# Attention scores in 32-partition quarters: two head groups alternating on TensorE

## Chip, cores and metric

One core of one Trainium2 chip. The metric is the device time of one run in microseconds. The kernel before takes 2457.62 us, the median of three runs between 2456.78 and 2461.76. It is one program with an instruction stream for each engine, written by hand with explicit semaphores: TensorE (PE; PEld is its weight load), VectorE (DVE), ScalarE (ACT), GpSimd (POOL) and SyncE (SP), which issues most DMAs.

## The reference, cut to what matters

Eight batches of 56 queries (width 128) pass through four layers, each a cross-attention over the same 1500 context rows and a feed-forward part. The change touches the attention of layers 0 and 1: 16 heads of width 8, layer 1 with a mask over keys.

```python
Q = _split_heads(q @ Wq + bq); K = _split_heads(k @ Wk + bk); V = _split_heads(v @ Wv + bv)
scores = jnp.einsum('bhqd,bhkd->bhqk', Q, K)
weights = jax.nn.softmax(scores, axis=-1)
x = jnp.einsum('bhqk,bhkd->bhqd', weights, V)
# layer 1: the same with
scores = jnp.where(mask == 0, jnp.float32(NEG), scores / jnp.sqrt(jnp.float32(D_K)))
```

## The kernel before, in words

Layers 0, 1 and 3 share one scheme (`unit_pe`, `unit_act`, `unit_dve`). A unit is eight heads of one batch, so a layer has 16 units. The 1500 keys lie in 12 chunks of 125. `KTT` holds K transposed: 128 partitions (16 heads of 8) by keys. `QP` holds Q transposed, once for each head, with every partition outside that head set to 0 (by POOL, L384), so a product over all 128 partitions gives a head's scores alone. `score` (L606 to L611) makes a chunk's scores for eight heads, 125 keys by 8 x 56 = 448 columns, in one f32 product; the profile records an f32 product as two matmuls. In layer 1 a bf16 product (L608) of the mask `MM` and eight side-by-side identities `I8` goes into the same PSUM bank first.

The scores go through the four banks of `PS` in turn. ACT copies each bank to `ST` (`copy_out`, L1099) and so gives it back; `used` counts these copies, and PE waits on it before it takes a bank again (`bank`). DVE takes the maximum over the chunks in `ACC` (`chunk_max`: L1395 for the first of two accumulators, L1400 after that; L1406 joins the two). PE turns `ACC` (L617), DVE reduces it (L1420) and puts the result on a diagonal (L1412), PE spreads it over the partitions (L624), DVE subtracts it in three parts of four chunks (`shift`, L1428), and ACT takes the exponentials of these parts (L1104). PE then weighs the values in three bursts (`weigh`, L642): 17 value columns of a head pair as the stationary operand, on four column strips of the array. The results go out through L1118 and L658 to `output` on DVE, and for every second unit through L671 and L679 to L681 to `add` (L1468).

The order within a slot is written by hand, each engine in its own function `slot`: while unit u is shifted and exponentiated, PE makes the scores of unit u+1 and weighs those of unit u-1. PE's slot is: weigh part 0, turn the maxima, scores 0 and 1, spread, scores 2 and 3, weigh part 1, scores 4 to 7 (in every second unit the output projection between them), weigh part 2, scores 8 and 9, turn the sums, scores 10 and 11, then preparation for the next batch: its keys (`kt`, L595) in even units, its values (L601) in odd ones. Layer 0 also transposes the context in even units (`ct`, L591, copied by L1078), with DVE's statistics (L1368, L1371) in the middle of its maxima. POOL makes masks and identities at the start, ahead of the small weight loads (L375); SP issues the inputs.

Of the kernel before, what the change touches and what calls it, by code (L numbers as in the profile page):

```python
# [9 lines left out]
BF16 = mybir.dt.bfloat16  # L10
I32 = mybir.dt.int32
# [7 lines left out]
NK = 1500  # L19
# [67 lines left out]
MARKS = {0: 56, 1: 52, 3: 52}  # L87
# [27 lines left out]
def megakernel(nc, A, scratch, out):  # L115
    ctx = ExitStack()
    with ctx:
# [87 lines left out]
        MI = flat[0:NQ, 11 * D:11 * D + NK].bitcast(I32)  # L205
        MM = sb("MM", [128, NK], BF16)
        I8 = sb("I8", [128, UNIT], BF16)
# [123 lines left out]
        def _(pool):  # L331
# [14 lines left out]
            for layer in (0, 1, 3):  # L346
# [14 lines left out]
            link(pool.memset(I8[:, :], 0.0))  # L361
# [190 lines left out]
        def _(pe):  # L552
# [8 lines left out]
            def unit_pe(layer):  # L561
# [351 lines left out]
            pe.wait_ge(S("mask_made"), 1)  # L913
# [128 lines left out]
        def _(act):  # L1042
# [16 lines left out]
            def unit_act(layer):  # L1059
# [271 lines left out]
        def _(dve):  # L1331
# [25 lines left out]
            def unit_dve(layer):  # L1357
# [28 lines left out]
                def chunk_max(cnt, ring, c, vp, last):  # L1386

                    _, n = ring.next()
                    if c in (0, 2):
                        return  # L1390
# [12 lines left out]
                def join_max(vp, last):  # L1403
                    dve.wait_ge(chain, last[0])
                    dve.wait_ge(chain, last[1])
# [136 lines left out]
            def top_dve():  # L1542
# [95 lines left out]
                for j in range(3, PAIRS):  # L1638
# [12 lines left out]
            dve.wait_ge(S("mask_in"), 16)  # L1651
            dve.tensor_scalar(MM[0:NQ, :].rearrange("q (c p) -> q c p", c=CH),
                              MI[:, :].rearrange("q (p c) -> q c p", c=CH), 0.0, BELOW,
                              ALU.is_equal, ALU.mult).then_inc(S("mask_made"), 1)
# [106 lines left out]
```

## Time and profile before

| what | value |
|---|---|
| median of three runs | 2457.62 us |
| the profiled execution: its own time; its span | 2459.91 us; 2458.2 us |
| mean granted TensorE clock | 0.832 of full speed |
| layer 0, first to last DG instruction (52.66 to 355.71 us) | 303.05 us, 15 units |
| layer 1, the same (464.68 to 766.53 us) | 301.85 us, 15 units |

A layer's stretch is read between the first and the last of its diagonal instructions (DG, L1412): one unit apart in a steady slot, two units making a batch. "Busy" is the time in which an engine has an instruction in flight; matmuls overlap, so a busy PE need not be a PE at its peak. "Idle before" names what ended the wait. The granted clock is 1.00 at 2.4 GHz and 0.50 at 1.2 GHz; a mean in between is a mixture.

### The profile page before, as it was taken

The numbers are of one execution on the slowest core, as the hardware profiler recorded it, in microseconds if no ns is written. First come the engines' busy times: TensorE is split into PE (matmuls) and PEld (weight loads), VectorE is DVE, ScalarE is ACT, GpSimd is POOL, SyncE is SP. The second block draws the span as 40 slices with busy tenths as digits, with TensorE's granted clock in tenths as the row PEclk, the third lists the DMA queues.
The fourth block names the chain that finished last, engine by engine and source line by source line (L and its number), as shares of the span: only waits on it lengthen the run. The fifth ranks groups of instructions, "written<-read, shape, count | busy, mean of one in ns | idle before, by whom it ended". The sixth has DMA issues, their size and how long they took to land.

```text
span 2458.2 us, 30876 instructions
## 1 busy us (share of the span) xinstructions
PE 1968.0 (80%) x9904; PEld 1202.4 (49%) x9904; DVE 1796.6 (73%) x2890; ACT 1047.3 (43%) x1534; POOL 935.9 (38%) x382
## 2 busy tenths in 40 slices
PE   5888986799997958777878787777686788888887
PEld 3454545455554436555655555555534344344444
DVE  3877771577675369888989889899522888888872
ACT  4666651566664333433333333333324444434441
POOL 2000300000000036665666666666402656566552
PEclk9999995899997976877667776776577999999997
DMA  2101220000000020000000000000000000000000
GB/s 63 51 26 50 80 57 1 13 26 13 25 25 14 0 66 1 26 0 26 0 26 25 1 25 0 26 0 13 0 3 30 19 13 13 12 9 4 12 0 4
DMA packets 13283, 49.12 MB, mean 20 GB/s; under 512 B 2039, under 2 KB 4904, under 8 KB 13058
## 3 DMA queue, kind: packets, MB, share of 16 engines
q1 hardware_dynamic: 9730, 38.64, 4.7%
q0 software_dynamic: 3456, 9.37, 1.3%
q8 instruction: 38, 0.62, 0.1%
q14 instruction: 59, 0.48, 0.1%
HBM read 41.64 MB, written 6.37 MB: 20 GB/s over the span
## 4 chain that ended last, share of the span: by engine, by line
PE 45%; DVE 19%; issue 18%; POOL 9%; ACT 7%; DVEq 1%; DMA 0%; ACTq 0%; POOLq 0%
PE PS L609 13%; POOL ST L457 5%; DVE ST L1428 4%; POOL ST L461 3%; PE PO L818 3%; DVE m L1562 3%; PE PS L799 3%; DVE VV L1566 3%; DVE NAT L1377 2%; PE PS L968 2%; PE TR L624 2%; PE PS L595 2%; PE PS L601 2%; PE PM L956 2%; PE PO L637 2%
## 5 line engine op out<-in xcount | busy, mean ns | idle before, releaser
L609 PE MATMUL PS<-QP,KTT 128*125 128x448 f32 (+1 forms) x1184 | 529.7, 564 | 33.8 <-ACT ST L1099 32.5
L457 POOL TENSOR_SCALAR ST<-ST,limit 128x1500 f32<-128x1500 f32 x64 | 303.2, 4737 | 316.6 <-DVE limit L1603 275.3
L1104 ACT ACTIVATE ST<-ST 125x1792 f32<-125x1792 f32 x144 | 245.3, 1704 | 373.1 <-DVE ST L1428 370.7
L1562 DVE MAX8 m<-VV 128x8 f32<-128x750 f32 x384 | 347.2, 931 | 15.6
L1099 ACT ACTIVATE ST<-PS 125x448 f32<-125x448 f32 (+1 forms) x592 | 297.5, 549 | 127.1 <-PE PS L609 126.3
L818 PE MATMUL PO<-VV,ST 125*128 125x17 f32 x1536 | 276.4, 324 | 83.4 <-ACT ST L1214 83.4
L1400 DVE TENSOR_TENSOR ACC<-ACC,ST 125x448 f32<-125x448 f32 (+1 forms) x400 | 281.7, 743 | 80.0 <-ACT ST L1099 73.2
L1428 DVE TENSOR_TENSOR ST<-ST,TR 125x1792 f32<-125x1792 f32 x144 | 286.1, 2015 | 64.5 <-PE TR L624 64.5
L609 PEld LDWEIGHTS PS<-QP,KTT 128*125 128x125 f32 (+1 forms) x1184 | 218.1, 192 | 211.4 <-issue 151.4
L818 PEld LDWEIGHTS PO<-VV,ST 125*128 125x128 f32 x1536 | 273.5, 271 | 97.7 <-ACT ST L1214 97.7
L799 PE MATMUL PS<-KTT,QB 128*128 128x500 f32 x384 | 264.5, 846 | 18.1 <-ACT KTT L1180 12.8
L384 POOL TENSOR_TENSOR QP<-QT,hmask 128x896 f32<-128x896 f32 x16 | 29.7, 1860 | 630.2 <-PE PO L642 490.1
L1196 ACT ACTIVATE ST<-ST,nb 128x1500 f32<-128x1500 f32 x64 | 98.9, 1545 | 348.7 <-POOL ST L461 346.3
L1566 DVE MATCH_REPLACE8 VV<-m,VV 128x750 f32<-128x750 f32 x256 | 235.3, 922 | 0.0
L461 POOL TENSOR_TENSOR ST<-ST 128x1500 f32<-128x1500 f32 x64 | 227.1, 3548 | 17.9 <-POOL ST L457 17.9
L811 PE MATMUL TR<-ident,ST 128*125 128x128 f32 x768 | 146.9, 340 | 97.9 <-POOL ST L461 87.6
L811 PEld LDWEIGHTS TR<-ident,ST 128*125 128x125 f32 x768 | 126.1, 239 | 141.5 <-issue 141.5
L524 POOL TENSOR_TENSOR SUB<-SUB,ST 125x896 f32<-125x896 f32 x64 | 140.3, 2193 | 66.8 <-ACT ST L1107 44.6
L799 PEld LDWEIGHTS PS<-KTT,QB 128*128 128x128 f32 x384 | 101.3, 281 | 130.1 <-issue 123.3
L1579 DVE TENSOR_TENSOR VV<-ST 128x750 f32<-128x750 f32 x64 | 120.5, 1883 | 54.6 <-ACT ST L1184 37.1
L1214 ACT ACTIVATE ST<-TR 125x512 f32<-125x512 f32 x192 | 107.4, 595 | 120.2 <-PE TR L811 120.1
L1184 ACT ACTIVATE ST<-PS 128x1500 f32<-128x1500 f32 x64 | 90.2, 1410 | 42.0 <-PE PS L799 41.9
(304 smaller groups left out, 2534.0 us busy)
## 6 DMA issues: line engine op xcount, KB each, us to landing
NAT<-in_ctx SPq DMA_DIRECT2D x24, 750.0 KB
CT<-ctx_transposed SPq DMA_DIRECT2D x16, 750.0 KB, 4.4
ctx_transposed<-CT SPq DMA_DIRECT2D x8, 750.0 KB, 3.4
big<-in_L_ffn_W POOLq DMA_DIRECT2D x2, 2048.0 KB, 12.5
big<-in_L_ffn_We POOLq DMA_DIRECT2D x2, 1024.0 KB, 7.4
ST<-in_L_xattn_Wkv POOLq DMA_DIRECT2D x1, 1024.0 KB, 5.8
wo<-in_L_xattn_Wo POOLq DMA_DIRECT2D x1, 512.0 KB, 12.7
ST<-in_L_xattn_Wq POOLq DMA_DIRECT2D x1, 512.0 KB, 4.0
```

The lines of the kernel that those rows point to most:

```text
L457: pool.tensor_scalar(P[:, j % 2, :], SC[:, j % 2, :], limit[:, j % 2:j % 2 + 1], None, ALU.is_ge).then_inc(S("reached"), 1)
L461: pool.tensor_tensor(P[:, j % 2, :], P[:, j % 2, :], E[:, :], ALU.mult).then_inc(S("p_ready2"), 1)
L609: pe.matmul(o, KTT[:, par, c * CK:c * CK + size(c)], QP[:, par, half * UNIT:(half + 1) * UNIT], start=(layer != 1), stop=True).then_inc(ma ...
L799: mm = pe.matmul(PS[:, n, 0:500], QB[:, 2 * j:2 * j + 2, :], KT[:, n * 500:(n + 1) * 500], start=True, stop=True)
L811: mm = pe.transpose(TR[0:CK, i % 2, n * 128:(n + 1) * 128], P[:, j % 2, c * CK:(c + 1) * CK], ident[:, :])
L818: mm = pe.matmul(PO[:, j * VW:(j + 1) * VW], PT[0:CK, j % 2, c, :], VP[0:CK, 0, c, j, :], start=(c == 0), stop=(c == CH - 1))
L1099: act.activation(SU[0:size(c), vp, c, :], o[0:size(c), 0:UNIT], ACT.Copy).then_inc(used, 1)
L1104: ins = act.activation(w, w, ACT.Exp, scale=SCALES[layer])
L1400: last[a] = cnt.mark(dve.tensor_tensor(ACC[0:k, vp, a, :], ACC[0:k, vp, a, :], SU[0:k, vp, c, :], ALU.max))
L1428: ins = dve.tensor_tensor(w, w, TR[0:CK, 1, 0:UNIT].rearrange("p (a n) -> p a n", a=1) .to_broadcast([CK, 4, UNIT]), ALU.subtract)
L1562: return mark(dve.max(into[:, 8 * r:8 * r + 8], of))
L1566: return mark(dve.match_replace(out=of, in_to_replace=found[:, 8 * r:8 * r + 8], in_values=of, imm_value=LOWEST))
```

## The change

In layers 0 and 1, four heads fill exactly 32 partitions. `score` now works on two chunks at once (it returns for odd c) and takes two banks. For each of the two chunks it makes four heads' scores from these heads' 32 partitions alone, 224 columns wide, first for one quarter of the partitions into the first bank, then for the next quarter into the second. A bank thus holds four heads of two chunks, where it held eight heads of one. The mask needs its own copy on each quarter: 32 partitions hold 32 of the 56 queries, so it lies there in two parts, and two narrow mask products go ahead of each score product. ACT's copy has the same size and writes two pieces. DVE takes one maximum of 896 elements for two chunks with a single accumulator: five in place of ten. The mask comes in eight DMAs, its conversion on DVE takes two instructions of 128 partitions in place of one of 56, and POOL makes the identities by eight selections. Layer 3 is as before.

```diff
-MARKS = {0: 56, 1: 52, 3: 52}
+MARKS = {0: 36, 1: 32, 3: 52}
+RG = 32
+GW = 4 * NQ
...
-        MI = flat[0:NQ, 11 * D:11 * D + NK].bitcast(I32)
-        MM = sb("MM", [128, NK], BF16)
-        I8 = sb("I8", [128, UNIT], BF16)
+        MI = flat[:, 11 * D:11 * D + 2 * NK].bitcast(I32).rearrange("p (s n) -> p s n", s=2)
+        MM = sb("MM", [128, 2, NK], BF16)
+        I8 = sb("I8", [128, 2, GW], BF16)
...
-            sp.dma_start(MI[:, :], A["mask_1x1xSxS2_ik1"][0, 0, :, :]).then_inc(S("mask_in"), 16)
+            for g in range(4):
+                for part in range(2):
+                    sp.dma_start(MI[RG * g:RG * (g + 1), part, :],
+                                 A["mask_1x1xSxS2_ik1"][0, 0, (NQ - RG) * part:(NQ - RG) * part + RG, :])\
+                      .then_inc(S("mask_in"), 16)
...
-            link(pool.memset(MM[:, :], 0.0))
-            i8 = I8[:, :].rearrange("p (h q) -> p h q", q=NQ)
-            link(pool.affine_select(out=i8, in_=i8, compare_op=ALU.not_equal, fill=1.0,
-                                    base=0, pattern=[[0, 8], [-1, NQ]], channel_multiplier=1))
+            link(pool.memset(I8[:, :, :], 0.0))
+            i8 = I8[:, :, :].rearrange("p s (h q) -> p s h q", q=NQ)
+            for g in range(4):
+                first = i8[RG * g:RG * (g + 1), 0, :, 0:RG]
+                rest = i8[RG * g:RG * (g + 1), 1, :, RG:NQ]
+                link(pool.affine_select(out=first, in_=first, compare_op=ALU.not_equal, fill=1.0,
+                                        base=0, pattern=[[0, 4], [-1, RG]], channel_multiplier=1))
...
                 def score(ring, c, par, half):
-                    o = bank(ring)[0:size(c), 0:UNIT]
-                    if layer == 1:
-                        pe.matmul(o, MM[:, c * CK:c * CK + size(c)], I8[:, :], start=True, stop=False)
-                    pe.matmul(o, KTT[:, par, c * CK:c * CK + size(c)],
-                              QP[:, par, half * UNIT:(half + 1) * UNIT],
-                              start=(layer != 1), stop=True).then_inc(made, 1)
...
+                    if c % 2:
+                        return
+                    two = [bank(ring), bank(ring)]
+                    for k in range(2):
+                        keys = slice((c + k) * CK, (c + k + 1) * CK)
+                        if layer == 1:
+                            for part in range(2):
+                                for i, o in enumerate(two):
+                                    g = 2 * half + i
+                                    pe.matmul(o[0:CK, k * GW:(k + 1) * GW], MM[RG * g:RG * (g + 1), part, keys],
+                                              I8[RG * g:RG * (g + 1), part, :], start=(part == 0), stop=False)
+                        for i, o in enumerate(two):
+                            g = 2 * half + i
+                            mm = pe.matmul(o[0:CK, k * GW:(k + 1) * GW], KTT[RG * g:RG * (g + 1), par, keys],
+                                           QP[RG * g:RG * (g + 1), par, GW * g:GW * (g + 1)],
+                                           start=(layer != 1), stop=True)
+                            if k:
+                                mm.then_inc(made, 1)
...
                 def copy_out(ring, c, vp):
                     o = bank(ring)
-                    act.activation(SU[0:size(c), vp, c, :], o[0:size(c), 0:UNIT], ACT.Copy).then_inc(used, 1)
...
+                    i, c0 = c % 2, c - c % 2
+                    act.activation(SU[0:CK, vp, c0:c0 + 2, i * GW:(i + 1) * GW],
+                                   o[0:CK, 0:UNIT].rearrange("p (k n) -> p k n", k=2), ACT.Copy).then_inc(used, 1)
...
                 def chunk_max(cnt, ring, c, vp, last):
...
+                    if layer < 3:
+                        if c % 2 == 0 or c == 1:
+                            return
+                        dve.wait_ge(used, n)
+                        w = SU[0:CK, vp, c - 1:c + 1, :]
+                        if c > 3:
+                            dve.wait_ge(chain, last[0])
+                        last[0] = cnt.mark(dve.tensor_tensor(ACC[:, vp, :, :], w,
+                                                             SU[0:CK, vp, 0:2, :] if c == 3 else ACC[:, vp, :, :],
+                                                             ALU.max))
+                        return
...
-            dve.wait_ge(S("mask_in"), 16)
...
+            dve.wait_ge(S("mask_in"), 16 * 8)
+            for part in range(2):
+                dve.tensor_scalar(MM[:, part, :].rearrange("q (c p) -> q c p", c=CH),
+                                  MI[:, part, :].rearrange("q (p c) -> q c p", c=CH), 0.0, BELOW,
+                                  ALU.is_equal, ALU.mult).then_inc(S("mask_made"), 1)
```

The order of instructions on PE, layer 1, around the spread of the maxima in an odd unit of the loop. Before (`I` and `MM` are the mask product, `QP` and `KTT` the scores):

```order
L624 MATMUL TR<-DG,ones 125x448
L575 REGISTER_ALU
L608 MATMUL PS<-I,MM 125x448
L609 MATMUL PS<-QP,KTT 125x448
L575 REGISTER_ALU
L608 MATMUL PS<-I,MM 125x448
L609 MATMUL PS<-QP,KTT 125x448
L633 REGISTER_ALU
L642 MATMUL PM<-ST,VV 17x112 x16
L575 REGISTER_ALU
```

After. L631 is the mask product and L635 the score product; L652 is the spread and L670 the weighing:

```order
L631 MATMUL PS<-I,MM 125x224 x4
L635 MATMUL PS<-QP,KTT 125x224 x2
L652 MATMUL TR<-DG,ones 125x448
L586 REGISTER_ALU x2
L631 MATMUL PS<-I,MM 125x224 x4
L635 MATMUL PS<-QP,KTT 125x224 x2
L631 MATMUL PS<-I,MM 125x224 x4
L635 MATMUL PS<-QP,KTT 125x224 x2
L661 REGISTER_ALU
L670 MATMUL PM<-ST,VV 17x112 x16
```

A chunk had one mask and one score product and a bank wait before each (the REGISTER_ALU of L575). Two chunks now have eight and four of 224 columns, behind two waits in a row (L586) that are both met before the first product.

The same on DVE, layer 0, behind the first two shifts. Before:

```order
L1428 TENSOR_TENSOR ST<-ST,TR 125x1792 x2
L1391 REGISTER_ALU
L1395 TENSOR_TENSOR ACC<-ST 125x448
L1391 REGISTER_ALU
L1395 TENSOR_TENSOR ACC<-ST 125x448
L1428 TENSOR_TENSOR ST<-ST,TR 125x1792
L1391 REGISTER_ALU
L1399 REGISTER_ALU
L1400 TENSOR_TENSOR ACC<-ACC,ST 125x448
L1391 REGISTER_ALU
L1399 REGISTER_ALU
```

After:

```order
L1473 TENSOR_TENSOR ST<-ST,TR 125x1792 x2
L1425 REGISTER_ALU
L1429 TENSOR_TENSOR ACC<-ST 125x896
L1473 TENSOR_TENSOR ST<-ST,TR 125x1792
L1425 REGISTER_ALU
L1428 REGISTER_ALU
L1429 TENSOR_TENSOR ACC<-ST,ACC 125x896
```

Two maxima of 448 stood between the second and the third shift, the first of which needed two copies from ACT. One of 896 stands there now and needs four.

## Rows read from the trace of the kernel before

**Rows 1.** The page: the engines' busy time, share of the span and instructions.

```profile
PE 1968.0 (80%) x9904; PEld 1202.4 (49%) x9904; DVE 1796.6 (73%) x2890; ACT 1047.3 (43%) x1534; POOL 935.9 (38%) x382
```

**Rows 2.** Windows: us; busy us and counts by engine; granted clock; DMA share, GB/s.

```profile
52.66:355.71 303.05, 266.87 (x2174) 147.00 (x2173) 239.12 (x463) 197.68 (x315) 34.02 (x37) 0.98 0.16 54
...
464.68:766.53 301.85, 276.61 (x2270) 162.77 (x2268) 215.18 (x288) 185.16 (x287) 10.30 (x6) 1.00 0.06 21
...
900.00:1700.00 800.00, 624.58 (x2500) 449.10 (x2500) 724.71 (x1153) 283.80 (x315) 502.18 (x126) 0.71 0.05 14
...
1960.00:2400.00 440.00, 365.38 (x1185) 185.87 (x1184) 362.71 (x363) 179.34 (x264) 263.36 (x125) 0.94 0.02 9
```

**Rows 3.** Chain of waits, one unit of layer 1: start, us, what.

```profile
570.24 0.75 PE PS L609 x2
...
570.99 0.19 PE PS L608
...
574.88 0.89 PE PO L642 x32
...
579.79 2.62 PE PS L601 x24
```

**Rows 4.** Groups by line and form, 464.68 to 766.53 (layer 1's units).

```profile
L1428 DVE TENSOR_TENSOR ST<-ST,TR 125x1792 f32<-125x1792 f32 x45 | 89.5, 2017 | 19.5 <-PE TR L624 19.5
L1099 ACT ACTIVATE ST<-PS 125x448 f32<-125x448 f32 x180 | 89.4, 552 | 19.7 <-PE PS L609 19.7
L1400 DVE TENSOR_TENSOR ACC<-ACC,ST 125x448 f32<-125x448 f32 x120 | 73.0, 633 | 28.2 <-ACT ST L1099 26.0
```

**Rows 5.** The same view, 52.66 to 355.71 (layer 0's units).

```profile
L1099 ACT ACTIVATE ST<-PS 125x448 f32<-125x448 f32 x180 | 88.0, 554 | 12.7 <-PE PS L609 11.8
```

**Rows 6.** Timeline, layer 0, VectorE: start, us, what, shapes, count.

```profile
226.52 2.41 DVE L1368 BATCH_NORM_STATS2 cstat<-NAT 125x6 f32<-125x128 f32 x12
...
230.38 2.23 DVE L1400 TENSOR_TENSOR ACC<-ACC,ST 125x448 f32<-125x448 f32 x4
```

**Rows 7.** Chain of waits: the first twelve score chunks of layer 0.

```profile
39.95 9.30 PE PS L609 x24
```

**Rows 8.** Timeline, TensorE: 64-partition products of alternating halves.

```profile
1855.99 0.27 PE L1006 MATMUL PS<-wo,ST 64*128 64x128 f32 x1
1856.00 0.37 PE L1003 MATMUL PS<-ST 64*128 64x128 f32 x1
```

**Rows 9.** Timeline, TensorE: products of 17 columns on four column strips.

```profile
225.45 0.96 PE L642 MATMUL PM<-ST,VV 125*17 125x112 f32 x32
```

**Rows 10.** Timeline, TensorE: scores of layer 0 behind a pause.

```profile
260.92 4.97 PE L609 MATMUL PS<-QP,KTT 128*125 128x448 f32 x8 [1.88 <-ACT ST L1099]
```

**Rows 11.** Windows (columns as in Rows 2): two batches' even units, then their slow part.

```profile
214.00:234.70 20.70, 18.00 (x146) 9.49 (x145) 17.31 (x44) 14.03 (x22) 0.00 (x0) 1.00 0.14 53
...
254.24:276.00 21.76, 19.56 (x146) 10.18 (x145) 17.60 (x45) 14.25 (x22) 0.00 (x0) 0.92 0.14 55
...
261.50:265.00 3.50, 3.50 (x7) 1.46 (x6) 3.26 (x4) 3.13 (x5) 0.00 (x0) 0.51 0.00 0
```

**Rows 12.** Windows: three stretches of TensorE without idle time.

```profile
418.00:428.00 10.00, 10.00 (x38) 5.67 (x36) 0.00 (x0) 0.00 (x0) 0.00 (x0) 0.50 0.00 0
...
1793.50:1803.00 9.50, 9.50 (x12) 3.43 (x12) 1.24 (x2) 2.45 (x3) 0.00 (x0) 0.50 0.01 2
...
812.00:822.00 10.00, 10.00 (x26) 4.23 (x25) 3.61 (x6) 3.37 (x6) 0.00 (x0) 1.00 0.00 0
```

**Rows 13.** Timeline, TensorE: what the first two of these consist of.

```profile
424.14 0.67 PE L906 MATMUL TR<-rows,ones 1*56 1x128 f32 x2
...
1796.58 1.70 PE L964 MATMUL TR<-GT,esel 8*128 8x448 f32 x2
```

**Rows 14.** Timeline, POOL at the start: the mask's fill and selection.

```profile
5.33 1.35 POOL L362 MEMSET MM<- 128x1500 bf16 x1
...
6.82 0.61 POOL L364 TENSOR_SCALAR_AFFINE_SELECT I<-I 128x448 bf16<-128x448 bf16 x1
```

More of the change, by code:

```diff
@@ L360, in _ @@
             link(pool.memset(VP[:, :, :, :, 0:1], 1.0))
-            link(pool.memset(I8[:, :], 0.0))
-            link(pool.memset(MM[:, :], 0.0))
-            i8 = I8[:, :].rearrange("p (h q) -> p h q", q=NQ)
-            link(pool.affine_select(out=i8, in_=i8, compare_op=ALU.not_equal, fill=1.0,
-                                    base=0, pattern=[[0, 8], [-1, NQ]], channel_multiplier=1))
+            link(pool.memset(I8[:, :, :], 0.0))
[5 more added lines that the diff above has]
+                                        base=0, pattern=[[0, 4], [-1, RG]], channel_multiplier=1))
+                link(pool.affine_select(out=rest, in_=rest, compare_op=ALU.not_equal, fill=1.0,
+                                        base=NQ - 2 * RG, pattern=[[0, 4], [-1, NQ - RG]],
+                                        channel_multiplier=1))
             for m, w, k in ((hmask, DH, NH), (pmask, HQ, 2), (pm, NQ, 2)):
@@ L605, in score @@
                 def score(ring, c, par, half):
-                    o = bank(ring)[0:size(c), 0:UNIT]
-                    if layer == 1:
-                        pe.matmul(o, MM[:, c * CK:c * CK + size(c)], I8[:, :], start=True, stop=False)
-                    pe.matmul(o, KTT[:, par, c * CK:c * CK + size(c)],
-                              QP[:, par, half * UNIT:(half + 1) * UNIT],
-                              start=(layer != 1), stop=True).then_inc(made, 1)
+                    if layer == 3:
+                        pe.matmul(bank(ring)[0:size(c), 0:UNIT], KTT[:, par, c * CK:c * CK + size(c)],
+                                  QP[:, par, half * UNIT:(half + 1) * UNIT],
+                                  start=True, stop=True).then_inc(made, 1)
+                        return
[17 more added lines that the diff above has]
+                                mm.then_inc(made, 1)
                 def maxima_turn(u, up):
@@ L912, in _ @@
             project_q(1)
-            pe.wait_ge(S("mask_made"), 1)
+            pe.wait_ge(S("mask_made"), 2)
             unit_pe(1)
@@ L1098, in copy_out @@
                     o = bank(ring)
-                    act.activation(SU[0:size(c), vp, c, :], o[0:size(c), 0:UNIT], ACT.Copy).then_inc(used, 1)
+                    if layer == 3:
+                        act.activation(SU[0:size(c), vp, c, :], o[0:size(c), 0:UNIT], ACT.Copy).then_inc(used, 1)
+                        return
+                    i, c0 = c % 2, c - c % 2
+                    act.activation(SU[0:CK, vp, c0:c0 + 2, i * GW:(i + 1) * GW],
+                                   o[0:CK, 0:UNIT].rearrange("p (k n) -> p k n", k=2), ACT.Copy).then_inc(used, 1)
                 def exps(u, up, p):
@@ L1388, in chunk_max @@
                     _, n = ring.next()
+                    if layer < 3:
+                        if c % 2 == 0 or c == 1:
+                            return
+                        dve.wait_ge(used, n)
[5 more added lines that the diff above has]
+                                                             ALU.max))
+                        return
                     if c in (0, 2):
@@ L1404, in join_max @@
                     dve.wait_ge(chain, last[0])
-                    dve.wait_ge(chain, last[1])
+                    if layer == 3:
+                        dve.wait_ge(chain, last[1])
                     dve.tensor_tensor(ACC[:, vp, 0, :], ACC[:, vp, 0, :], ACC[:, vp, 1, :], ALU.max)\
@@ L1649, in _ @@
             dve.wait_ge(S("const"), 1)
-            dve.wait_ge(S("mask_in"), 16)
-            dve.tensor_scalar(MM[0:NQ, :].rearrange("q (c p) -> q c p", c=CH),
-                              MI[:, :].rearrange("q (p c) -> q c p", c=CH), 0.0, BELOW,
-                              ALU.is_equal, ALU.mult).then_inc(S("mask_made"), 1)
-            dve.wait_ge(S("mask_made"), 1)
+            dve.wait_ge(S("mask_in"), 16 * 8)
[3 more added lines that the diff above has]
+                                  ALU.is_equal, ALU.mult).then_inc(S("mask_made"), 1)
+            dve.wait_ge(S("mask_made"), 2)
             dve.wait_ge(S("x_in"), 16)
```

## The prediction

> **What bounds the kernel now.** I read the page first, then windows, the chain of waits, groups by line, and timelines. The page [rows 1] shows TensorE busiest at 80%, but that is a mean over stages, so layers 0 and 1 are read alone. In their 15 steady units TensorE is busy 266.87 of 303.05 us and 276.61 of 301.85 us, VectorE 239 and 215 us, with a granted clock of 0.98 and 1.00, which is 2.4 GHz [rows 2]. A unit lasts 20.2 us and 20.1 us, a batch of two units 40.4 and 40.2 us.
>
> The chain of waits through a unit of layer 1 [rows 3] is made of TensorE work from the first returned bank to the next turning of the maxima: a chunk costs 0.75 us for its score product and 0.19 us for its mask product, together 0.94 us, with the weighing (0.89 us) and the preparation (2.62 us) between. It is a close race, though. VectorE's chain (reduce, diagonal, three shifts of 2.02 us, the maxima, the join) ends within a fraction of a microsecond of it. What TensorE's scores cost is best read at ScalarE, which takes them away: its copies waited 19.7 us for scores in layer 1 [rows 4] and 11.8 us in layer 0 [rows 5]. That is about what faster scores can give back; behind it VectorE binds.
>
> **Part 1, the products.** The number of columns streamed is the same: two chunks were 2 x 448 and are 4 x 224. One after the other that is no gain. It is one if products on different partition quarters run together. No 32-partition pair is in the trace; the nearest rows are 64-partition products on alternating halves [rows 8]: one of each half starts at 1855.99 and 1856.00 us. The other neighbour is the weighing [rows 9]: 32 records of 112 columns in 0.96 us. A record of 448 takes 0.375 us (0.75 for two), so one of 112 takes 0.094 us, and 32 in a row would take 3.0 us; four strips ran together. So I take full overlap for two quarters: a pair of chunks goes from 1.50 to 0.75 us in layer 0. With masks it goes from 1.88 us to 0.75 plus 0.37 us (eight mask products of 224 columns at 0.094 us, two at a time), 1.12 us. The ends: no overlap, 1.50 and 2.25 us; full, 0.75 and 1.12 us.
>
> With that, ScalarE's waits for scores go: scaled from 15 to 16 units, -21.0 us in layer 1 and -12.6 us in layer 0.
>
> **Part 2, the maxima in pairs.** From 448 to 1792 elements a VectorE operation goes from 0.633 to 2.017 us [rows 4], so 896 elements cost 0.633 + 0.461 = 1.09 us. Four maxima in a row took 2.23 us [rows 6]; two wide ones take 2.18 us plus their serial wait: nothing. But between the second and third shift both forms wait for ScalarE's fourth copy, and behind it stand 1.09 us in place of 0.63 us: the third shift starts 0.46 us later. In the even units of layer 0 VectorE also has the statistics: 226.52 to 230.38 us is 3.86 us before the last four maxima [rows 6]. There VectorE is the bound, and the 0.46 us counts in full: 8 x 0.46 = +3.7 us. In the other 24 units half of it hides behind TensorE's preparation: +5.5 us.
>
> **Part 3, changes of shape.** Scores now differ in shape from the turning, the spread and the preparation, not only from the weighing: six more changes per unit. The nearest price is that of the weighing: 0.89 us on the chain for 8 x 0.094 = 0.75 us of streaming, 0.14 us each, 0.84 us per unit. Most fall into pauses; I put 0.15 us per unit on the path: +5 us, with ends 0 and +27 us. The Trainium skill (TensorEngine Tiling, Key Properties) says that changing the tiling mode drains TensorE. If each drain delays the chain, the upper end holds, and the sum with the clock unchanged would be 22 us longer.
>
> **Part 4, the ramps and the start.** Before the first unit TensorE made twelve chunks in 9.30 us [rows 7]; then ScalarE's twelve copies (0.55 us each [rows 5], overlapping somewhat) and VectorE's five wide maxima (5.5 us) bind: -2.5 us, and in layer 1, where twelve chunks take 12 x 0.94 = 11.3 us, -3.5 us. At the start POOL loses the fill of 1.35 us and one selection of 0.61 us [rows 14] and gains eight smaller selections, none above 0.61 us: between -0.5 and +2.9 us, taken as +1, because the bias loads that TensorE waits for are queued behind them. SP's seven more DMAs push the later loads back, but the products that need them wait for the bias anyway, and VectorE's second mask conversion lies ahead of its first wait for the context: nothing for either.
>
> The sum with the clock as it was: -21.0 - 12.6 + 3.7 + 5.5 + 5 - 6 + 1 = -24.4 us.
>
> **Part 5, the clock.** TensorE's work per batch falls, from 266.87 / 7.5 = 35.6 us to 26.6 us in layer 0 (24 chunks at 0.375 us less) and from 36.9 to 27.8 us in layer 1 (12 x 1.88 down to 12 x 1.12). It then pauses more. The pause in front of chunk 4 was 1.88 us [rows 10]; it grows by the 0.75 us (layer 0) that scores 2 and 3 save and by one copy, since two banks must be free: about 3 us. Already now four such places in layer 0 lead to a stretch at 1.2 GHz: the eight records behind that pause took 4.97 us instead of 3.0, in a stretch with a clock of 0.51 [rows 10, 11], and the unit lasts 21.76 instead of 20.70 us, 1.06 us more [rows 11].
>
> Worse, it matters what the products are. From 418 to 428 us TensorE had no idle time, and the clock stayed at 0.50; so it did from 1793.5 to 1803 us. From 812 to 822 us, equally full, it was 1.00 [rows 12]. The first stretch has a third of its products on one partition, the second half of its time on eight or one [rows 13]; the third is nearly all 128 partitions. Products on few partitions did not bring the clock back. A quarter is 32 partitions, two together 64, and half of TensorE's work here would be of that kind. The Trainium skill (TensorE: Matmul & The Clock Gate, Part 1) lets the clock follow whether TensorE is busy or idle and makes no difference by partitions. By that rule the sum would be the one without a clock term or nearly so, 2435 us; rows 12 and 13 do not agree with it.
>
> The size is the unknown. Lower end: no more slow stretches, 0. Upper end: the clock never returns, a batch is twice the work, 53.2 and 55.6 us: 8 x (12.8 + 15.4) = +226 us on the time before. Nearest in pauses is the top-k layer (900 to 1700 us), TensorE busy 78% of it, clock 0.71; layer 3 has 83% and 0.94 [rows 2]. I take 0.71, because here both pauses and products work against the clock: 58% of the time at 1.2 GHz. In a batch of some 44 us those 25.5 us hold 12.8 us of work too much. Half of TensorE's idle time per batch (13.4 and 10.5 us, from batches of 40 and 38.3 us) hides some: 12.8 - 6.7 = 6.1 us and 12.8 - 5.3 = 7.5 us remain, times 8: +109 us.
>
> **The sum.** 2459.9 - 24.4 + 109 = 2544.5 us against the profiled execution's own time. The median of the runs is 2.3 us below that; I forecast **2543 us**. 0.2% is 4.9 us, about what a measurement of this kernel can tell from no change.
>
> **Rivals.**
> - *The clock holds* (chance 0.15): products on 32 partitions count like any other, and pauses of 3 us are bridged by what surrounds them. Then 2459.9 - 24.4 = 2435 us, faster. For it: layer 1 has no slow stretch now although it pauses too. Against: rows 10 to 13. It decides if no more than some 20 slow stretches are added, since each costs up to 1.06 us.
> - *The clock drops in most units and comes back at once* (0.22): the pause of 3 us does it, the slow scores that follow are dense enough to end it. 28 more stretches at 0.5 to 1.06 us are +14 to +30 us: 2450 to 2466 us, centre 2458, no change.
> - *The quarters do not run together* (0.06), so that the change doesn't do what it says. Layer 0 then gains nothing, layer 1 adds 0.37 us for each pair, five of six on the path: 16 x 1.85 = +30 us, with +9 for the maxima and +5 for shapes 2504 us. Rows 8 and 9 speak against it.
> - *The forecast, the clock mostly low in both layers* (0.57): 2495 to 2585 us as its own range, 0.08 of the 0.57 above.
>
> The range of 2437 to 2585 us leaves out the lower part of the first rival (0.07) and the top of the last case (0.08). Faster by over 0.2%: the first rival and a fifth of the second, 0.18. Within 0.2%: half of the second and a little of the last, 0.13. Slower: 0.69.
>
> **What would show it.** Right: score records of two quarters starting together and a pair in 0.75 us where the clock is full; ScalarE's waits for scores near zero in full-clock units; maxima of 1.09 us; the granted clock of layers 0 and 1 near 0.7, layer 1 slowed more than layer 0; layers 2 and 3 as before. Wrong: a clock of 0.95 or more in both layers (the first rival), slow stretches that are short and single (the second), or a pair of 1.5 us at full clock (the third).

## The result and the profile after

The changed kernel takes 2581.05 us, the median of three runs (2579.75 to 2584.41), against 2457.62 us: a ratio of 1.0503, 95% interval 1.0483 to 1.0524. It is 123.4 us slower; the forecast was 85 us slower, in a range of 2437 to 2585. The profiled execution has a span of 2579.3 us, 121.1 us more than the 2458.2 us of before.

The page, then the same windows as in [rows 2]: layer 0, layer 1, the top-k layer, layer 3. The windows of the layers run from the first to the last diagonal instruction as before; the columns are those of [rows 2].

```profile
PE 2044.3 (79%) x11248; PEld 1325.0 (51%) x11248; DVE 1796.1 (70%) x2731; ACT 1045.9 (41%) x1534; POOL 935.6 (36%) x388
```

```profile
51.70:391.84 340.14, 284.48 (x2534) 195.62 (x2532) 230.96 (x389) 198.82 (x315) 32.18 (x37) 0.74 0.15 48
502.44:887.93 385.49, 341.08 (x3168) 234.23 (x3164) 205.71 (x213) 184.29 (x287) 11.02 (x6) 0.68 0.05 17
890.00:1690.00 800.00, 620.22 (x2503) 423.61 (x2501) 673.74 (x1109) 280.54 (x320) 425.89 (x112) 0.73 0.06 17
2081.00:2521.00 440.00, 365.16 (x1185) 185.69 (x1184) 362.94 (x364) 179.22 (x264) 263.08 (x125) 0.94 0.02 9
```

All of it lies in the two layers. Up to the first diagonal 1.0 us is gained, layer 0 takes 340.14 us where it took 303.05 (+37.1), the stretch between the layers 1.6 us more, layer 1 takes 385.49 us where it took 301.85 (+83.6), and what follows 0.3 us less: +121 us. The granted clock fell from 0.98 and 1.00 to 0.74 and 0.68. Layers 2 and 3 are what they were.

TensorE's timeline shows what a pair of chunks costs: layer 0 at full and at half clock, and layer 1's mask and score products at full clock.

```profile
192.35 1.02 PE L635 MATMUL PS<-QP,KTT 32*125 32x224 f32 x8
193.30 0.96 PE L670 MATMUL PM<-ST,VV 125*17 125x112 f32 x32
197.13 2.57 PE L635 MATMUL PS<-QP,KTT 32*125 32x224 f32 x16 [2.86 <-ACT ST L1131]
...
221.36 1.86 PE L635 MATMUL PS<-QP,KTT 32*125 32x224 f32 x8
223.15 1.70 PE L670 MATMUL PO<-ST,VV 125*17 125x112 f32 x32
...
600.51 0.40 PE L631 MATMUL PS<-I,MM 32*125 32x224 bf16 x4
600.75 0.55 PE L635 MATMUL PS<-QP,KTT 32*125 32x224 f32 x4
601.14 0.35 PE L631 MATMUL PS<-I,MM 32*125 32x224 bf16 x4
601.33 0.55 PE L635 MATMUL PS<-QP,KTT 32*125 32x224 f32 x4
```

The two quarters run together. Eight records of a pair take 0.95 us from their start to that of the weighing behind them; one after the other they would take 1.50. Without overlap the four mask records and four score records of one chunk would need 0.37 + 0.75 us; here the next chunk's follow 0.63 us behind (600.51 to 601.14). At half clock the same pair of layer 0 takes 1.79 us (221.36 to 223.15), more than two chunks took before, 1.50 [rows 3]. The pause in front of chunk 4 is 2.86 us, where 1.88 stood in [rows 10].

The groups that answer to [rows 4, 5], first of layer 0, then of layer 1:

```profile
L1131 ACT ACTIVATE ST<-PS 125x448 f32<-125x448 f32 x180 | 85.6, 549 | 29.1 <-PE PS L635 29.1
...
L1429 DVE TENSOR_TENSOR ACC<-ST,ACC 125x896 f32<-125x896 f32 x60 | 66.9, 1115 | 33.4 <-ACT ST L1131 32.0 <-DVE ACC L1429 0.5
```

```profile
L1131 ACT ACTIVATE ST<-PS 125x448 f32<-125x448 f32 x180 | 86.3, 544 | 70.5 <-PE PS L635 70.3
...
L1429 DVE TENSOR_TENSOR ACC<-ST,ACC 125x896 f32<-125x896 f32 x60 | 65.4, 1090 | 85.3 <-ACT ST L1131 85.1
```

ScalarE's waits for scores did not go. They rose from 11.8 to 29.1 us and from 19.7 to 70.3 us, because either layer spends more than half of its time at half clock: a mean of 0.74 means 52% of it, one of 0.68 means 64%.

### The profile page after: what moved, and what is told of

Same layout as the page of the kernel before. It is cut to its first block, busy times and chain, and to the rows that moved or that the text cites. A ratio compares the mean times of both kernels' runs of the same rounds, so it can differ in the third digit from the quotient of the medians.

```text
span 2579.3 us, 33205 instructions
## 1 busy us (share of the span) xinstructions
PE 2044.3 (79%) x11248; PEld 1325.0 (51%) x11248; DVE 1796.1 (70%) x2731; ACT 1045.9 (41%) x1534; POOL 935.6 (36%) x388
## 4 chain that ended last, share of the span: by engine, by line
PE 45%; DVE 20%; issue 18%; POOL 9%; ACT 6%; DVEq 1%; DMA 0%; SPq 0%; ACTq 0%; POOLq 0%
PE PS L635 7%; POOL ST L468 5%; DVE ST L1473 4%; PE PS L618 4%; POOL ST L472 3%; PE PS L612 3%; DVE m L1607 3%; PE PO L846 3%; PE PS L606 2%; DVE VV L1611 2%; PE PS L631 2%; DVE NAT L1410 2%; PE TR L652 2%; PE PS L827 2%; PE PS L996 2%
## 5 line engine op out<-in xcount | busy, mean ns | idle before, releaser
L635 PE MATMUL PS<-QP,KTT 32*125 32x224 f32 x1536 | 289.2, 490 | 42.8 <-ACT ST L1131 42.2
L395 POOL TENSOR_TENSOR QP<-QT,hmask 128x896 f32<-128x896 f32 x16 | 28.6, 1792 | 734.0 <-PE PO L670 586.3
L1429 DVE TENSOR_TENSOR ACC<-ST,ACC 125x896 f32<-125x896 f32 x128 | 141.1, 1102 | 125.6 <-ACT ST L1131 124.0
L1131 ACT ACTIVATE ST<-PS 125x448 f32<-125x448 f32 x384 | 183.5, 546 | 110.3 <-PE PS L635 110.0
L635 PEld LDWEIGHTS PS<-QP,KTT 32*125 32x125 f32 x1536 | 174.3, 257 | 74.6 <-ACT ST L1131 50.1
L618 PE MATMUL PS<-QP,KTT 128*125 128x448 f32 (+1 forms) x416 | 184.6, 579 | 4.8 <-ACT ST L1128 4.0
L1624 DVE TENSOR_TENSOR VV<-ST 128x750 f32<-128x750 f32 x64 | 134.3, 2099 | 38.4 <-ACT ST L1217 36.5
L1247 ACT ACTIVATE ST<-TR 125x512 f32<-125x512 f32 x192 | 107.4, 596 | 121.1 <-PE TR L839 121.0
```

The lines of the kernel that those rows point to most:

```text
L618: pe.matmul(bank(ring)[0:size(c), 0:UNIT], KTT[:, par, c * CK:c * CK + size(c)], QP[:, par, half * UNIT:(half + 1) * UNIT], start=True, st ...
L635: mm = pe.matmul(o[0:CK, k * GW:(k + 1) * GW], KTT[RG * g:RG * (g + 1), par, keys], QP[RG * g:RG * (g + 1), par, GW * g:GW * (g + 1)], sta ...
L1131: act.activation(SU[0:CK, vp, c0:c0 + 2, i * GW:(i + 1) * GW], o[0:CK, 0:UNIT].rearrange("p (k n) -> p k n", k=2), ACT.Copy).then_inc(used, 1)
```

## The experiments

Two theories stood against each other once the clock was seen to be low. **Pauses**: TensorE has less to do, stands still for longer in front of chunk 4, and loses the clock by that. **Partitions**: products on 32 partitions neither keep the clock nor bring it back, however full TensorE is. Each experiment's windows run from its first to its last diagonal of layers 0 and 1 (15 units each). Where a time has no ratio beside it, the kernel ran once.

### Filling the pause

```diff
+                    if layer < 3 and not (first or last or drain):
+                        for _ in range(10):
+                            pe.matmul((PO, PM)[s % 2][:, 256:384], ident[:, :], ones[:, :], start=True, stop=True)
                     scores(4)
```

> The changed kernel with ten added products of 128 x 128 on all partitions per unit in layers 0 and 1, whose results nothing reads, in TensorE's pause in front of chunk 4 (2.3 to 2.9 us wide at full clock). If the pauses alone take the clock away: granted clock 0.95 or more in both layers, layer 0 about 296 us, layer 1 about 288 us between their first and last diagonal, 2435 to 2445 us in all. If it is mainly that 32-partition products do not bring the clock back, the added products help only where they stand: clock 0.80 to 0.90, 2460 to 2520 us. If neither matters, the added work costs where the clock is low anyway: over 2581 us.

It took 2492.96 us, ratio 1.0134 (1.0117 to 1.0151):

```profile
54.30:368.35 314.05, 270.77 (x2814) 193.84 (x2811) 236.58 (x389) 195.21 (x315) 34.32 (x37) 0.90 0.16 52
474.44:790.48 316.04, 292.18 (x3448) 211.57 (x3444) 213.83 (x214) 181.85 (x287) 11.04 (x6) 0.89 0.06 21
```

More work on TensorE, 88 us less time. The cost of the change is the clock, and no instruction reads the products that gave it back. But it came back to 0.90, not to 1.00, as the theory of the partitions had it.

### The same pairs over all 128 partitions

```diff
-                            mm = pe.matmul(o[0:CK, k * GW:(k + 1) * GW], KTT[RG * g:RG * (g + 1), par, keys],
-                                           QP[RG * g:RG * (g + 1), par, GW * g:GW * (g + 1)],
+                            mm = pe.matmul(o[0:CK, k * GW:(k + 1) * GW], KTT[:, par, keys],
+                                           QP[:, par, GW * g:GW * (g + 1)],
```

> The changed kernel with its pairs of chunks, its banks and its wide maxima, but each 224-column score product over all 128 partitions, so that two of them run one after the other and a pair takes 1.50 us again. This prices the pairing and the maxima without the quarters. Expected with the clock near 1.00: 2459.9 + 9 for the maxima + 0 to 5 for shapes and the wait for two banks = 2465 to 2475 us. If the wait for two banks alone were enough to lose the clock: 0.90 or less, 2490 us or more.

It took 2563.85 us (ratio 1.0413, 1.0396 to 1.0431), some 90 us above what was expected, with the clock at 0.96 in both layers:

```profile
54.90:372.58 317.68, 273.98 (x2533) 220.49 (x2531) 231.65 (x388) 196.15 (x315) 33.81 (x37) 0.96 0.15 51
487.58:870.40 382.82, 348.48 (x3167) 237.36 (x3165) 205.90 (x213) 184.78 (x287) 12.99 (x6) 0.96 0.05 17
```

Layer 0 is near the expectation: 14.6 us more than before, the price of pairs, wide maxima and a few slow stretches. Layer 1 is as slow as in the changed kernel although its clock is high, and the expectation had no place for that. TensorE's timeline of layer 1 at full clock has most of the reason:

```profile
590.20 0.40 PE L631 MATMUL PS<-I,MM 32*125 32x224 bf16 x4
590.53 1.02 PE L635 MATMUL PS<-QP,KTT 128*125 128x224 f32 x4
591.49 0.40 PE L631 MATMUL PS<-I,MM 32*125 32x224 bf16 x4
```

From mask to score 0.33 us pass for 0.19 us of streaming, from score to the next mask 0.96 for 0.75. Each change between 32-partition and 128-partition products costs 0.14 to 0.21 us, twice per chunk. The Trainium skill (TensorEngine Tiling, Key Properties) says that such a change drains TensorE; these rows agree. In the changed kernel mask and score have the same 32 partitions, and only the ends of a group pay.

That is not the whole of the 81 us that layer 1 lost. Its steady units take 23.4 and 24.4 us where they took 19.8 and 20.9, which is 53 us over fifteen. Another 21 us lie in four units (31.8, 26.2, 31.9 and 26.2 us): twice in the layer TensorE stands for over 6 us, waiting for nothing that the profile shows. The section on the two versions that missed comes back to this. The rest is in the first two units.

### Twice the products in their quarters

```diff
+                        for i, o in enumerate(two):
+                            g = 2 * half + i
+                            pe.matmul(o[0:CK, k * GW:(k + 1) * GW], KTT[RG * g:RG * (g + 1), par, keys],
+                                      QP[RG * g:RG * (g + 1), par, GW * g:GW * (g + 1)],
+                                      start=True, stop=True)
                         if layer == 1:
```

> The changed kernel with every score product in its quarter made twice (the first result is overwritten by the second). A pair takes 1.50 us in layer 0 as in the kernel with full rows, so TensorE is as full, but with 32-partition products. If only fullness counts, it behaves as that kernel: clock near 1.00, within 20 us of it. If products on few partitions count less: the clock is lower than in the changed kernel or the same (0.50 to 0.75) though the pauses are gone, 2620 to 2800 us.

It took 2728.56 us. The first two lines are the layers; then two stretches of layer 0, both without idle time on TensorE.

```profile
53.10:471.29 418.19, 383.92 (x3254) 290.70 (x3251) 230.89 (x389) 201.18 (x315) 32.25 (x37) 0.72 0.12 40
581.73:1034.29 452.56, 426.24 (x3890) 317.57 (x3886) 206.77 (x214) 185.40 (x287) 13.16 (x6) 0.70 0.04 15
230.00:250.00 20.00, 20.00 (x106) 14.16 (x105) 11.55 (x35) 10.06 (x16) 0.00 (x0) 0.50 0.20 78
250.50:257.50 7.00, 7.00 (x104) 5.10 (x103) 3.98 (x4) 1.30 (x2) 0.00 (x0) 1.00 0.00 0
```

A pair now streams for 1.50 us, as in the kernel with full partitions, whose clock was 0.96 in layer 0; here it is 0.72. For 20 us on end TensorE had no idle time and stayed at 1.2 GHz, and in this stretch the clock rose only behind the keys' products on all 128 partitions:

```profile
244.80 0.96 PE L640 MATMUL PS<-QP,KTT 32*125 32x224 f32 x4
245.68 4.99 PE L606 MATMUL PS<-CT,wk 128*128 128x500 f32 x6
250.60 0.96 PE L675 MATMUL PO<-ST,VV 125*17 125x112 f32 x32
```

Once up, it outlived the next 32-partition products (from 252.06 us), and fell at about 260.4 us, behind a pause of 1.86 us. That would fit a part of the pauses in losing it.

### Fewer partitions in the kernel before

The cleanest test leaves the kernel before as it is and only halves, then quarters, the partitions under a score product.

```diff
-                    pe.matmul(o, KTT[:, par, c * CK:c * CK + size(c)],
-                              QP[:, par, half * UNIT:(half + 1) * UNIT],
+                    rows_ = slice(64 * half, 64 * half + 64) if layer < 3 else slice(0, D)
+                    pe.matmul(o, KTT[rows_, par, c * CK:c * CK + size(c)],
+                              QP[rows_, par, half * UNIT:(half + 1) * UNIT],
```

> The kernel before, in which each 448-column score product of layers 0 and 1 reads only the 64 partitions that hold the unit's eight heads. Banks, copies, maxima, order and the number of columns are those of the kernel before; only the partitions under a score product are half as many. If the clock follows how full TensorE is in time, nothing changes: 2457 to 2463 us, clock 0.98 and 1.00 in the two layers. If products on fewer partitions count less, both layers lose clock though TensorE is no less full: 0.75 to 0.95, 2480 to 2560 us.

> The same with the first 32 of these 64 partitions, so that four of a unit's eight heads get no scores of their own; the result leaves them out. Again nothing else is moved. If only fullness counts: 2457 to 2463 us. If partitions count: a lower clock than with 64 partitions, 0.55 to 0.80 in the two layers, 2560 to 2680 us.

They took 2632.42 us (ratio 1.0698, 1.0647 to 1.0749, from two runs of 2621.68 and 2643.16) and 2811.2 us, both more than was expected. With 64 partitions:

```profile
53.90:445.12 391.22, 365.53 (x2176) 187.38 (x2174) 240.26 (x464) 203.24 (x315) 31.96 (x37) 0.74 0.13 41
559.12:932.10 372.98, 358.38 (x2271) 154.56 (x2270) 215.62 (x289) 187.51 (x287) 10.14 (x6) 0.93 0.05 17
```

With 32:

```profile
58.90:477.71 418.81, 396.75 (x2176) 199.64 (x2174) 239.59 (x463) 204.06 (x315) 31.65 (x37) 0.68 0.12 39
602.10:1120.96 518.86, 504.97 (x2271) 206.01 (x2270) 217.89 (x288) 190.33 (x287) 10.12 (x6) 0.64 0.04 12
```

In layer 0 nothing differs from the kernel before but the partitions, and the clock goes from 0.98 to 0.74 and 0.68, the time from 303 to 391 and 419 us, though TensorE is busy for 93% and 95% of it, and was for 88% before. That settles it: partitions count, not only whether TensorE is busy. Nor is it the change between partition counts that takes the clock: layer 1 over full partitions has most of these changes, and kept 0.96. The Trainium skill (TensorE: Matmul & The Clock Gate, Part 1) lets the clock follow busy or idle alone; these windows contradict it. Layer 1 with 64 partitions kept 0.93, helped by its mask products on all 128, and lost 71 us for the most part by the changes between 128 and 64 partitions: its units at full clock took 23.1 and 24.1 us, where they took 19.8 and 20.9, 49 us over fifteen. That is what the expectation had left out.

### Layer 1 without its mask products

```diff
-                        if layer == 1:
+                        if layer == 5:
                             for part in range(2):
```

(with `start=True` in the score products).

> The changed kernel without the mask products of layer 1, so that layer 1's scores are made like layer 0's; the mask is left out of the result. If the mask products in eight narrow pieces are what makes layer 1 lose more than layer 0 (83.6 against 37.1 us), layer 1 takes about as long as layer 0 less its context work, 330 to 345 us in place of 385.5, some 2530 us in all. If layer 1 is slower for another reason, 2560 us or more.

2535.75 us, and layer 1 with 0.71 like layer 0's 0.73, in 334.42 us:

```profile
504.47:838.89 334.42, 282.72 (x2450) 187.11 (x2448) 205.69 (x213) 182.91 (x287) 11.71 (x6) 0.71 0.05 19
```

So the mask products account for 51 us of layer 1, 3.4 us per unit, the two stops of TensorE described below included. Not all of it is loss: at full clock the narrow mask products stream for 6 x 0.37 = 2.2 us in a unit, and the wide ones of the kernel before took 12 x 0.19 = 2.3 us. That kernel was not run without its mask, so how much of the 46.5 us by which layer 1 lost more than layer 0 is theirs stays open.

### Holding the clock

With the pause filled, TensorE still stood for 0.65 and 1.27 us at the turning of the sums, with chunks 10 and 11 behind it. The profile puts the longer wait down to ScalarE's copy of the weighed values and names nothing for the shorter one. These two went ahead of it:

```diff
                     scores(9)
+                    if layer < 3:
+                        scores(10)
...
-                    for c in range(10, chunks):
+                    for c in range(10 if layer == 3 else 12, chunks):
```

> The changed kernel with the ten added full products per unit of the first filled kernel, and with score chunks 10 and 11 issued ahead of the turning of the sums instead of behind it, because TensorE stood still for 0.65 and 1.27 us there until ScalarE had copied the weighed values. If that stop was on the path and took the clock with it: clock 0.95 or more, units of 18.3 to 19.5 us, 2440 to 2468 us. If the scores now come ahead of something that is awaited, or the clock is lost to the products themselves: 2480 us or more.

> The changed kernel with that change of order alone, without added products. The clock stays near that of the changed kernel (0.65 to 0.78), since the long pause in front of chunk 4 and the 32-partition products remain: 2555 to 2582 us. If the stop at the turning of the sums were what takes the clock away, it would come back: under 2500 us.

Order alone: 2563.61 us, clock 0.75 and 0.67, so it gives some 17 us and hardly any clock. Both: 2454.2 us, ratio 0.9973 (0.9961 to 0.9986), slightly faster than the kernel before:

```profile
54.50:358.35 303.85, 261.88 (x2814) 190.02 (x2812) 237.51 (x389) 192.63 (x315) 35.12 (x37) 0.92 0.16 53
465.68:753.56 287.88, 270.25 (x3448) 200.35 (x3444) 213.75 (x214) 179.77 (x287) 11.03 (x6) 0.96 0.07 23
487.70:750.50 262.80, 249.48 (x3346) 186.82 (x3344) 199.50 (x199) 168.19 (x270) 11.03 (x6) 1.00 0.07 25
```

The last line: behind its first unit layer 1 kept the full clock for 262.8 us. ScalarE's copies in the two layers of this kernel:

```profile
L1136 ACT ACTIVATE ST<-PS 125x448 f32<-125x448 f32 x180 | 83.8, 571 | 3.6 <-PE PS L635 3.6
...
L1136 ACT ACTIVATE ST<-PS 125x448 f32<-125x448 f32 x180 | 84.7, 571 | 4.6 <-PE PS L635 4.6
```

With the clock mostly full, the waits for scores do go: from 11.8 to 3.6 us in layer 0 and from 19.7 to 4.6 us in layer 1. Layer 1 is 14.0 us shorter than before, layer 0 0.8 us longer.

Next VectorE's third shift went ahead of the first wide maximum:

```diff
-                    for c in range(4):
-                        maxima(c)
+                    if layer == 3:
+                        for c in range(4):
+                            maxima(c)
                     shift(u, s % 2, 2)
+                    if layer < 3:
+                        for c in range(4):
+                            maxima(c)
```

> The filled and reordered kernel, in which VectorE makes the third shift ahead of the first wide maximum instead of behind it. The wide maximum needs four copies of ScalarE, and VectorE stood still for 1.56 us in front of it in every unit of both layers, with the third shift queued behind. Where VectorE is the bound (layer 0 with the statistics) up to 1.5 us per unit goes, in layer 1 less, because ScalarE's third exponential stands behind copies anyway: layer 0 280 to 295 us, layer 1 280 to 288 us, 2425 to 2442 us. If the wait only moves elsewhere: 2446 to 2460 us.

> The kernel before (no quarters) with five full products in its pause in front of chunk 4 and with the third shift ahead of the first maxima. It says what these two edits bring without the change. The four slow stretches of layer 0 go (4 us), and VectorE's waits of 0.70 and 0.24 us per unit: 2440 to 2456 us. If the quarters themselves bring the 20 us of the forecast once the clock holds, this kernel is slower than the filled quarter kernel by 10 to 25 us; if they bring nothing, the two are within 5 us.

The quarter kernel took 2444.59 us, ratio 0.9955 (0.9941 to 0.9969), the fastest of all; its layer 0 missed the expected 280 to 295 us. The kernel before with the filled pause (five products in place of ten) and the third shift moved, but with chunks 10 and 11 where they were, took 2454.47 us, ratio 0.9991 (0.9982 to 1.0000). First the quarter kernel's layers, then those of the other:

```profile
54.30:352.37 298.07, 254.65 (x2814) 185.81 (x2812) 237.81 (x389) 192.66 (x315) 33.92 (x37) 0.94 0.16 55
458.99:746.05 287.06, 270.48 (x3448) 200.45 (x3444) 206.99 (x214) 179.78 (x287) 15.06 (x6) 0.96 0.07 23
```

```profile
52.60:351.94 299.34, 280.57 (x2315) 161.57 (x2313) 236.32 (x463) 196.96 (x315) 33.22 (x37) 0.99 0.16 54
460.91:762.76 301.85, 295.00 (x2410) 179.43 (x2408) 212.68 (x288) 185.17 (x287) 10.39 (x6) 1.00 0.06 21
```

So the quarter kernel is 14.8 us shorter in layer 1 and 1.3 us in layer 0. That is about what the quarters are worth with the clock held, not exactly: the other kernel lacks the move of chunks 10 and 11, and the quarter kernel's clock still stands at 0.94 and 0.96, against 0.99 and 1.00.

### Two versions that missed

> The same with ten more full products ahead of the first unit of layers 0 and 1 and the ten of each unit in the first unit too. The first units of the two layers ran at 0.64 and 0.56 of the clock and took 23.2 and 24.8 us, where a unit at full clock takes 18.2 to 19. If full products bring the clock up there: 5 to 10 us less than the kernel without them. If the clock needs more than these: no difference, or 2 to 5 us more for the added work.

> Quarters, wide maxima and ten full products in layer 1 alone; layer 0 as in the kernel before with five full products in its pause, and the third shift ahead of the first maxima in both layers. With the clock held, the quarters brought layer 1 from 301.9 to 287.1 us and layer 0 nothing (298.1 against 299.3 us without quarters, and a first unit at a low clock). If that reading is right, both layers keep their better form: layer 0 about 299 us, layer 1 about 287 us, 2432 to 2442 us in all, and the runs lie closer together than those of the kernel with quarters in both layers. If layer 1's gain hung on layer 0's form: 2450 us or more.

Filling the start as well gave 2454.3 us (ratio 0.9989, 0.9970 to 1.0008), the quarters in layer 1 alone 2462.44 us (1.0015, 1.0006 to 1.0024). The first gained in its first units (20.0 instead of 21.6 us, 21.9 instead of 25.0), and the second's layer 0 was as expected (299.36 us). What failed in both is the middle of layer 1, 297.25 and 305.30 us in all; the first also had two slow units late in layer 0 (23.2 and 22.1 us instead of 19.3 and 20.7, the clock at 0.61 from 293 to 300 us), whose cause stays open. TensorE's timeline of the second of them, and the window behind it:

```profile
574.90 2.78 PE L612 MATMUL PS<-wv,CT 128*125 128x128 f32 x24
579.31 0.38 PE L670 MATMUL PM<-ST,VV 125*17 125x112 f32 x6 [1.62 <-issue]
583.68 1.65 PE L670 MATMUL PM<-ST,VV 125*17 125x112 f32 x26 [3.99 <-issue]
```

```profile
583.10:596.80 13.70, 13.12 (x106) 9.17 (x106) 7.46 (x6) 4.11 (x6) 0.00 (x0) 0.50 0.01 2
```

At the turn of TensorE's loop it stands for 1.62 us ahead of the weighing and for 3.99 us in the middle of it, waiting for nothing that the profile shows, and the clock is at half for the next 13.7 us. The two units take 25.8 and 22.2 us, where the fastest kernel took 20.3 and 18.2. It happens at both turns of the loop that the layer has; at the second the stops are 1.83 and 4.53 us. The other version stands for 2.76 us a little later, among its scores.

The changed kernel has it too, with 2.54 us at 653.57 (its unit lasts 28.6 us) and 2.54 us at 758.49 (31.0 us), and so has the kernel with full partitions (1.73 and 4.39 us, then 1.85 and 4.38 us):

```profile
650.57 0.46 PE L670 MATMUL PM<-ST,VV 125*17 125x112 f32 x9 [0.60 <-issue]
653.57 0.77 PE L670 MATMUL PM<-ST,VV 125*17 125x112 f32 x23 [2.54 <-issue]
```

The DMA queue that carries instructions, in layer 1's units, for the kernel before and for the changed one:

```profile
q8 instruction: 8, 0.13, 0.2%
```

```profile
q8 instruction: 30, 0.49, 0.6%
```

Packets by the matmul records of 15 units, over all kernels: 8 to 10 packets at 2174 to 2830 records (in layer 0 of the changed kernel, and in layer 1 without masks, 9), 30 to 35 at 3167 to 3890 (layer 1 of the changed kernel; layer 0 of the kernel with products made twice, 3254). In layer 1 of the kernel before no packet starts between 564.6 and 744.4 us; in the changed kernel they come all through the layer, one in some 13 us. The reading is that the loop of layer 1 has grown beyond what is kept, and is loaded again at every turn.

The stops end when instructions have come: in the changed kernel, in the one with quarters in layer 1 alone and in the one with full partitions, TensorE goes on 1.3 to 1.5 us behind the end of a packet of 16 KB (652.30, 582.35 and 638.36 us). The next context of 750 KB is transferred at the same time, but that is not enough to make the stop. In the changed kernel the packets were under way (651.13 and 756.04 us) before that transfer began (651.84 and 757.02 us). And the fastest kernel had a packet in the midst of its own (577.70 to 578.67, the transfer from 575.86 to 579.58 us), while its weighing ran on behind the short stop:

```profile
575.60 0.96 PE L670 MATMUL PM<-ST,VV 125*17 125x112 f32 x32 [1.61 <-issue]
```

What differs is how far TensorE gets on the instructions that it has: 6 or 9 of the 32 products of the weighing in the kernels that stop long, all 32 and the scores behind them in the fastest. Where a packet's border falls in the loop would make that difference; no run tries it apart.

## Why the prediction was right, and where it was off

**The direction and the mechanism.** The deciding step was Part 5: products on few partitions would not keep or return the clock. It holds, by the kernels with 64 and 32 partitions and the one with doubled products. Filling the pause gave 88 us back, but the filling is itself made of products on all partitions, so that it does not tell the two theories apart. The kernel with 64 partitions does: its order and its waits for banks are those of the kernel before, and layer 0 fell to 0.74. How much of the 121 us the longer pause takes by itself stays open. The size of the clock term, 0.71, was borrowed from another layer by resemblance, and half of TensorE's idle time was taken to hide some of it without a row for that half; that layer 0 came to 0.74 and 5.4 us per batch is luck in part. The result, 2581, lies near the upper end of the range, 2585.

**The overlap** (Part 1) was full, as forecast, and its rival fell.

**The sum with the clock as it was** was -24.4 us. Units at full clock in the filled kernel give -0.4 us per batch in layer 0 (18.8 + 21.1 against 19.5 + 20.8) and -2.3 in layer 1 (19.6, and 20.6 less the 1.8 us by which its key products ran slow, against 20.9 + 19.8): -21.6 us over eight batches. The total is close, its parts less so. Within it:

- Part 1 took ScalarE's waits, 12.6 and 21.0 us, as time given back. With the clock held the waits fell by 8.2 and 15.1 us (11.8 to 3.6, 19.7 to 4.6), but only layer 1 became shorter by about as much (14.0 us). In layer 0 less came back than -12.6 us and Part 2's +3.7 us make together: 0.4 us per batch. VectorE seems to bind there, for moving its third shift forward took 5.8 us from layer 0 and 0.8 us from layer 1.
- Part 2: the third shift starts 6.52 us behind the first (198.98 against 192.46), where it was 6.06 in layer 1 (571.66 against 565.60) and 6.07 in layer 0 (202.91 against 196.84), 0.46 us as worked out. Not seen was the other side, VectorE's 1.56 us of idle time there, which a change of order takes away.
- Part 3: a change of shape was put at 0.14 us; the pair of 0.95 us for 0.75 of streaming shows 0.10 at either end.
- Part 4: the start gained 1.0 us (1.5 forecast). The ramp of layer 1 was to gain 3.5 and the stretch between the layers took 1.6 more: eight of its twelve chunks ran at half clock, behind nothing but 32-partition products.

**The size of the clock term** is where the forecast was off, and in layer 1 alone. One figure, 0.71 in a batch of 44 us, served both layers. Layer 0 had 0.74 in a batch of 45.35 us (340.14 / 7.5): 5.4 us more than its 39.9 us at full clock, for 6.1 forecast. Layer 1 had 0.68 in a batch of 51.4 us, so 33 us at half clock and not 25.5: 12.9 us more than its 38.5, for 7.5 forecast. The 5.4 us missing there are 43 us over eight batches, about the whole of the miss (38 us), since layer 0 came out 6 us below. Two things were left out: the mask products, which stand on 32 partitions as well and run at 1.2 GHz with the scores, and the two stops at the turns of the loop, 5.1 us.

So the clock cost 121.1 + 21.6 = 143 us, the stops and the slow ramp of layer 1 included, where 109 had been put.

**The rivals.** That the clock holds fell with the first window. So did the one that it drops and returns at once, with 2450 to 2466 us; even the filled kernel, at 0.90, took 2493 us. The quarters do run together, which was the third.

## What to carry to other kernels

Before a product is put on fewer partitions to run two at once, ask what TensorE's clock lives on: here products on 32 or 64 partitions left it at 1.2 GHz for half of a layer and more, once for 20 us on end without idle time, and that cost more than six times what the rest of the change gave (143 against 21.6 us). Unread products on all partitions in a pause can hold the clock, and are worth trying wherever an idle stretch and a low clock meet; with two changes of order they turned a loss of 5% into a gain of 0.45% here, of which the kernel before got 0.1% from a filled pause and one change of order. And count the instructions of a loop when products are cut narrower: once it seems to be loaded anew at each turn, the engine can stand there for some us, and a small edit elsewhere can bring that stop or take it away.

## What the runs showed of the hardware

- The granted clock depends on partitions. Layer 0 of the kernel before, same products in the same order: 0.98 with 128 partitions, 0.74 with 64, 0.68 with 32.
- Products that alternate between 32 and 128 partitions cost 0.14 to 0.21 us at each change (at full clock); mask and score products on the same quarters next to nothing (0.63 us for 0.56 us of streaming).
- The instruction queue carried 8 to 10 packets in 15 units with up to 2830 matmul records, 30 to 35 with 3167 or more. In layer 1 of the latter TensorE stood at a turn of the loop, where the profile names no wait, for 1.6 us in the fastest kernel and up to 6.4 us with quarters in layer 1 alone; with products made twice for 0.3 us at most.
